# One-column count matmuls, and the self-loop flags first, in a relational graph layer

**Trace summary.** The page is one execution under the profiler, slowest core; times in us unless marked ns, Lnnn a source line. Parts: engine busy times, 40 slices in busy tenths (PEclk is TensorE's granted clock), DMA queues, the critical chain, the costliest instruction groups (busy, mean ns, idle before and its releaser), DMA issues.

```text
span 1247.9 us, 15301 instructions
## 1 busy us (share of the span) xinstructions
PE 698.6 (56%) x4294; PEld 603.1 (48%) x4294; DVE 721.1 (58%) x2325; ACT 413.6 (33%) x846; POOL 771.9 (62%) x821
## 2 busy tenths in 40 slices
PE   0265556656466776646456464564636565375556
PEld 0144445555355565535445364553635464364545
DVE  5654666766675655555455554555645565464558
ACT  3672233233232333324232242423324242242330
POOL 7366665666666666666666666666666666666620
PEclk9976767667676677767767777686776877777678
DMA  7365111111111111111111111111111111111100
GB/s 231 101 163 129 49 49 43 46 50 48 45 48 48 50 47 49 49 46 49 49 49 47 47 49 49 49 47 47 49 47 49 49 49 47 47 49 49 49 25 9
DMA packets 51608, 71.42 MB, mean 57 GB/s; under 512 B 13843, under 2 KB 36662, under 8 KB 51526
## 3 DMA queue, kind: packets, MB, share of 16 engines
q0 software_dynamic: 25632, 52.55, 16.5%
q1 hardware_dynamic: 25894, 17.90, 5.2%
HBM read 63.99 MB, written 6.40 MB: 56 GB/s over the span
## 4 chain that ended last, share of the span: by engine, by line
DVE 36%; another core or an unknown queue 32%; PE 20%; issue 6%; DVEq 1%; ACT 1%; ACTq 0%
DVE ring L1006 9%; PE acc L1465 8%; DVE onehot L992 7%; DVE x_all L1089 5%; DVE fin L1041 5%; PE fin L1499 4%; DVE blk L1047 3%; PE zp L1488 2%; PE zp L1507 2%; PE acc L1469 2%; PE acc L1472 1%; DVE x_all L1079 1%; ACT hT L619 1%; DVEq L980 1%
## 5 line engine op out<-in xcount | busy, mean ns | idle before, releaser
L499 POOL DMA_INDIRECT hg<-h_table,src_i x777 | 744.6, 958 | 416.9 <-issue 204.9
L1465 PE MATMUL acc<-onehot,hg 128*128 128x104 f32 (+2 forms) x1602 | 432.0, 389 | 69.2 <-issue 48.3
L1465 PEld LDWEIGHTS acc<-onehot,hg 128*128 128x128 f32 x1602 | 312.3, 242 | 112.2 <-issue 61.1
L1488 PE MATMUL zp<-ident,ring 1*116 1x1 f32 x400 | 45.4, 230 | 402.6 <-ACT hT L619 391.6
L1488 PEld LDWEIGHTS zp<-ident,ring 1*116 1x116 f32 x400 | 42.7, 204 | 415.7 <-issue 415.7
L1006 DVE TENSOR_TENSOR ring<-ring,acc 128x512 f32 x267 | 181.4, 680 | 104.8 <-remote 70.3
L992 DVE TENSOR_SCALAR onehot<-iota,key_f 128x104 f32<-128x104 f32 (+2 forms) x801 | 230.2, 309 | 11.0 <-issue 3.0
L619 ACT ACTIVATE hT<-zp 128x116 f32<-128x116 f32 x50 | 13.4, 268 | 649.3 <-DVE fin L1041 619.0
L1469 PE MATMUL acc<-onehot,ones_bf 128*128 128x104 bf16 (+2 forms) x801 | 216.1, 270 | 2.8 <-issue 2.8
L1089 DVE SCALAR_TENSOR_TENSOR x_all<-fin,inv,x_all 116x128 f32<-116x128 f32 x400 | 137.8, 344 | 126.1 <-remote 125.0
L1041 DVE SCALAR_TENSOR_TENSOR fin<-ring,zp 128x464 f32<-128x464 f32 x100 | 64.5, 645 | 179.9 <-remote 177.0
(11 more groups left out here) (145 smaller groups left out, 333.4 us busy)
## 6 DMA issues: line engine op xcount, KB each, us to landing
hg<-h_table,src_i POOLq DMA_INDIRECT x777
out<-x_all SPq DMA_DIRECT2D x53, 58.0 KB
x_all<-in_x SPq DMA_DIRECT2D x7, 384.0 KB, 4.3
h_table<-h_all SPq DMA_DIRECT2D x7, 384.0 KB
h_all<-h_table SPq DMA_DIRECT2D x5, 504.0 KB
x_all<-in_x SPq DMA_DIRECT2D x5, 504.0 KB
w_sb<-in_L_gnn_W SPq DMA_DIRECT2D x1, 512.0 KB
h_all<-h_table SPq DMA_DIRECT2D x1, 448.0 KB
```

Of the source, the lines that this page charges most:

```text
L499: nc.gpsimd.indirect_dma_start(out=hg[:, slot_of(t), :], out_offset=None, in_=x if g < XG else table, in_offset=bass.IndirectOffsetOnAxis( ...
L1465: nc.tensor.matmul(both[:, 0, :, a:e], hg[:, slot, :], hot.rearrange("p (r n) -> p r n", r=R), start=(j == 0), stop=(j == n - 1), skip_gro ...
L1488: last = nc.tensor.transpose(cntT[:, r:r + 1], ring[0:1, 1, r, at:at + BLK], ident[0:1, 0:1])
```

**Timings so far.**

- median of 3 runs: 1250.02 us (1249.63 to 1250.58)
- profiled execution: 1249.63 us, span 1247.9 us
- TensorE matmul / weight load busy: 698.6 / 603.1 us
- VectorE busy: 721.1 us
- ScalarE busy: 413.6 us
- GpSimd busy: 771.9 us
- count matmuls (L1469): 801, 216.1 us, mean 270 ns
- flag matmuls (L1472): 267, 84.6 us, mean 317 ns
- mean granted TensorE clock: 0.743

**Reference program.**

```python
h = jnp.maximum(_layernorm(x, axis=-1), 0.0)
out = h @ W_root + bias
for r in range(8):
    m = (edge_type == r).astype(x.dtype)
    msg = h[src] @ W[r] * m[:, None]
    agg = segment_sum(msg, dst, num_segments=n)
    cnt = segment_sum(m, dst, num_segments=n)
    out = out + agg / jnp.maximum(cnt, 1.0)[:, None]
return x + out
```

**Change tried.** The count matmul of a tile takes one column of ones as its weights and writes its counts to partition 0 only, where the count transposes read them; the other partitions of the counts half now hold the flags alone. The flag matmul goes from the end of each group to its start, so that it opens the PSUM bank, and the signal that the group is summed comes from the last count matmul.

```diff
                 both = acc[:, q, :, :].rearrange("p a (r n) -> p a r n", r=R)
+                pe.wait_ge(loophot_ready, g + 1)
+                nc.tensor.matmul(acc[:, q, 1, :], flags_bf[:, :], loophot[:, q, :],
+                                 start=True, stop=False, skip_group_check=True)
                 for j in range(n):
...
                     nc.tensor.matmul(both[:, 0, :, a:e], hg[:, slot, :], hot.rearrange("p (r n) -> p r n", r=R),
-                                     start=(j == 0), stop=(j == n - 1), skip_group_check=True)
+                                     start=False, stop=False, skip_group_check=True)
 
                     halves = hot.bitcast(bf16).rearrange("p (r n h) -> p r n h", r=R, h=2)[:, :, :, 1]
-                    nc.tensor.matmul(both[:, 1, :, a:e], ones_bf[:, :], halves,
-                                     start=False, stop=False, skip_group_check=True)
-                pe.wait_ge(loophot_ready, g + 1)
-                nc.tensor.matmul(acc[:, q, 1, :], flags_bf[:, :], loophot[:, q, :],
-                                 start=False, stop=True, skip_group_check=True).then_inc(group_summed, 1)
+                    last = nc.tensor.matmul(both[0:1, 1, :, a:e], ones_bf[:, 0:1], halves,
+                                            start=False, stop=(j == n - 1), skip_group_check=True)
+                last.then_inc(group_summed, 1)
```

**Forecast.** The prediction took the loop's chain of waits as the bound, about 22 us an iteration; 0.13 us saved less 0.05 us twice gave 0.03 us per iteration, some 1.5 us over 50, hence 1249 us, range 1243 to 1256.

**After the run.** The kernel needs nearly the same time, 0.44% more.

| | before | after |
|---|---|---|
| median | 1250.02 us (1247.11 to 1250.58, 11 runs) | 1255.17 us (1251.79 to 1258.04, 10 runs) |
| ratio | | 1.0044, 95% interval 1.0031 to 1.0056 |
| profiled execution, span | 1249.63, 1247.9 us | 1258.71, 1257.0 us |
| TensorE matmul / weight load busy | 698.6 / 603.1 us | 937.1 / 636.2 us |
| VectorE, ScalarE, GpSimd busy | 721.1, 413.6, 771.9 us | 721.9, 413.1, 771.7 us |

The account below looks back on a forecast made before the run.

Parts of the forecast that it names:

- The load of ones runs under the float32 product: Count matmuls in the loop: the load of ones is hidden under the longer float32 product before it, so counted as nothing.
- The row of a one-column load, 80 ns: Profile row for count matmul weights: a one-column float32 load took 80 ns, against 127 ns for 128 columns of ones.
- TensorE is on the chain for some 8 us of the iteration.: Loop over blocks: TensorE holds some 8 us of a 22 us iteration's chain, with six count and two flag matmuls.
- The change leaves the number of TensorE instructions as it is.: Loop over blocks: TensorE's instruction count is unchanged and nothing is taken from VectorE, so the chain's waits stay.
- A start of the group cheaper by 0.13 us: First group after the count transposes: exposed flags load (114 ns) replaces exposed hg load (242 ns), saving about 0.13 us.
- relations dearer by twice 0.05 us: After a group: relations' loads run under a count matmul (0.16 us), not the flag matmul (0.21 us); costs 0.05 us, twice.
- 0.03 us gained in each of 50 iterations: Loop over blocks: the sum of the start's saving and the relations' cost, some 1.5 us gained over 50 iterations.
- The other side as the prediction put it: Loop: no saving at the start, relations' loads less covered after three groups, up to 0.05 us each; 1258 us; slower: chance 0.2.

**Why the prediction was wrong.**

The prediction was 1249 us, no change, from 1243 to 1256 us; the kernel took 1255.17 us against 1250.02 us, a ratio of 1.0044 (1.0031 to 1.0056). The time lies within the range, but the forecast was no change, and the change is slower.

**The main cause.** It has two parts.

The narrow weights are one. Between full weights of 128 columns, a count matmul with one column loses the overlap of its weight load with the product before it, and of the next load with the counts. TensorE's matmuls went from 698.6 to 937.1 us busy, and the idle time ahead of the loads of ones from 5.1 to 181.9 us. With the flags first and 128 columns of ones the matmuls took 704.8 us, with 65 columns 698.9 us, and with the three narrow matmuls of a group together 753.4 us. One column in the loop, on top of the flags first, took 1242.23 us where 128 columns took 1239.03 us on the same chip.

The other part is the wait that came to the front of each group with the flags. The kernel before with that wait moved, and no matmul moved, had 252 more waiting instructions and was 0.25% slower (0.14% to 0.36%); on the same chip the whole change was 0.53% slower (0.39% to 0.67%). On another chip the flags first with full columns were 0.39% slower (0.25% to 0.53%), with 65 columns 0.24% (0.08% to 0.39%), and with one column in the loop 0.60% (0.45% to 0.76%). So each part gives something like half of the loss, and the runs settle it no closer. Whether the wait costs by the added instructions or by what it holds back wasn't separated, nor the place of the flag matmul from that of its wait.

**"The load of ones runs under the float32 product", and it was counted as nothing.** This is the step that failed. The row of a one-column load, 80 ns, said what a load lasts, and not when it may begin; it came from a matmul that stood alone, after 0.66 us in which TensorE was idle. Here a group at full clock went from 1.20 to 1.88 us, since the load of ones began only with its own matmul.

**"TensorE is on the chain for some 8 us of the iteration."** On this chain the prediction priced its terms. It held for the chain as drawn and not for the pace. In 19 steady iterations TensorE was busy 99 us longer, and they took 419.9 instead of 419.5 us: the idle time of TensorE, some 10 us of each iteration, took it all in. Behind the loop there is no such slack: that end took 49.0 instead of 46.0 us, and 46.2 us with the wait moved alone. The rest was lost in the loop, most of it in two iterations at about 410 to 457 us, which went from 24.3 and 16.0 us to 25.9 and 21.8 us (the one after them gave 3.4 us back). TensorE was busy for 23.9 of the 25.9 us, but with the wait moved alone the two took 27.0 and 21.3 us as well, so this loss can't be put down to the narrow weights alone; there it was made good by 518 us and another came at 584 to 610 us, and that stays unexplained. Where in the loop they cost their share isn't shown.

**"The change leaves the number of TensorE instructions as it is."** This failed too: true of matmuls, false of waits, 15553 instructions instead of 15301. The prediction counted nothing for them, and they go with about half of the loss.

**A start of the group cheaper by 0.13 us, relations dearer by twice 0.05 us, 0.03 us gained in each of 50 iterations.** None of it can be seen; in the steady loop not even 5 us of TensorE's busy time an iteration (99 us in 19) moved the end.

**The other side as the prediction put it**, less cover for the relations' loads, up to 1258 us: the time came out that way, but this cause is not shown. With the flags first only in the seven groups behind the loop, where relations follow the groups at once, the ratio was 1.0003 (0.9994 to 1.0012); in the loop it wasn't tried apart from the wait.

**What to carry to other kernels.**

A matmul with few columns of weights among full ones can cost more than a full one: look at whether its weight load still starts under the matmul before it, and if it must be narrow, put the narrow ones side by side. Where an engine has slack in the steady loop, look at the tail and at the iterations that do other work besides, before adding work to it. Count the waits as well as the operations when an instruction moves.

**What the runs showed of the hardware.**

- One column of weights between weights of 128 columns: at full granted clock the load of ones came 0.17 us after the preceding load had ended and began with its own matmul; with 65 columns the loads ran ahead again. What lies between 1 and 65 wasn't tried.
- Fewer columns did not make a load shorter in proportion: 127 ns for 128 columns of ones, 138 ns for 65, 79 ns for one (means of 801 loads each).
- In one iteration looked at closely, releases come long after the matmuls that they belong to, and that stays unexplained. In the kernel before, VectorE and GpSimd wait for what TensorE has recorded as done at 705.2 us, and both go on at 714 us:

```profile
704.81 0.27 PE L1472 MATMUL acc<-loophot,flags_bf 96*128 96x256 bf16 x1
...
704.92 0.26 PE L1481 MATMUL zp<-ident,h_all 116*128 116x116 f32 x1
...
714.04 0.65 DVE L1041 SCALAR_TENSOR_TENSOR fin<-ring,zp 128x464 f32<-128x464 f32 x1 [4.77 <-remote]
...
714.24 0.95 POOL L499 DMA_INDIRECT hg<-h_table,src_i  x1 [2.13 <-remote]
```

  The matmuls of the changed kernel end later in the iteration, at 717.8 us for the same transpose, and the two engines go on at 719.78 and 719.98 us; the iteration stays at 22.1 us. The gathers alone take 18.8 us of it, 15 of them, one every 1.25 us.
- The same program took 1234.6 us on one chip and 1249.9 us on another, 1.2% apart, more than any change measured here.
